# Expert layer of a fused network: every token through all eight experts, or gathered lists of 128 tokens for one expert each

**Profiler page.** How to read it: one execution, slowest core, us unless ns; L and a number is a source line. 1 busy time by engine, 2 the same in 40 slices (tenths; PEclk the granted TensorE clock), 3 DMA queues, 4 the chain that set the end, 5 groups by cost and what they waited for, 6 DMA issues and landing times. The chain is left out here.

```text
span 770.9 us, 12187 instructions
## 1 busy us (share of the span) xinstructions
PE 708.0 (92%) x4588; PEld 557.3 (72%) x4588; DVE 460.8 (60%) x1158; ACT 310.1 (40%) x637; POOL 227.0 (29%) x251
## 2 busy tenths in 40 slices
PE   3999999998988999999999999988998999999997
PEld 2677867577855876687867668756866888888886
DVE  3187769657357755387741465376757465656665
ACT  4565522116424752575421136433734333141320
POOL 4230032123422001120051053322003547465572
PEclk9999999999999999999999999999998999999999
DMA  8522010100000000310000040000000212222001
GB/s 223 139 55 73 1 60 5 38 1 1 1 1 1 1 1 1 101 31 2 2 1 19 23 154 1 1 1 1 1 1 1 107 46 78 77 77 78 0 1 42
DMA packets 15179, 27.98 MB, mean 36 GB/s; under 512 B 3029, under 2 KB 10470, under 8 KB 14097
## 3 DMA queue, kind: packets, MB, share of 16 engines
q1 hardware_dynamic: 14672, 27.04, 11.3%
q0 software_dynamic: 448, 0.17, 0.1%
HBM read 22.92 MB, written 4.27 MB: 35 GB/s over the span
## 5 line engine op out<-in xcount | busy, mean ns | idle before, releaser
L690 PE MATMUL ps<-ident_r 128*128 128x512 f32 x430 | 144.3, 440 | 6.5 <-DVE slots_k_tok L1732 5.0
L539 POOL TENSOR_TENSOR rstd<-veps,half_neg 128x1 f32<-128x1 f32 x57 | 31.0, 551 | 327.4 <-DVE veps L1570 327.4
L1628 DVE TENSOR_REDUCE neg_max<-ps 98x2 fp32r<-98x392 f32 (+3 forms) x168 | 96.1, 577 | 46.4 <-PE ps L1071 16.8
L1272 ACT ACTIVATE shared_work<-ps 128x512 f32<-128x512 f32 (+2 forms) x144 | 75.8, 531 | 75.8 <-PE ps L869 51.3
L690 PEld LDWEIGHTS ps<-ident_r 128*128 128x128 f32 x430 | 76.0, 195 | 22.8 <-DVE slots_k_tok L1732 7.7
L710 PE MATMUL ps<-yP,w_high 128*128 128x512 f32 x288 | 83.0, 397 | 3.2 <-DVE w_low L1875 2.3
L655 POOL TENSOR_TENSOR h_low<-he,h_high 128x512 fp32r<-128x512 f32 x48 | 61.8, 1291 | 66.3 <-DVE h_high L1907 50.0
L1480 ACT ACTIVATE silu<-ps 128x512 f32<-128x512 f32 x48 | 28.7, 598 | 117.4 <-PE ps L710 117.4
L1903 DVE TENSOR_TENSOR he<-ps,silu 128x512 f32<-128x512 f32 x48 | 33.1, 690 | 58.2 <-ACT silu L1480 44.6
L710 PEld LDWEIGHTS ps<-yP,w_high 128*128 128x128 f32 x288 | 53.4, 190 | 16.2 <-issue 3.6
L710 PE MATMUL ps<-yP,w_low 128*128 128x512 f32 x192 | 59.8, 393 | 0.0
(11 more groups left out here) (276 smaller groups left out, 1425.1 us busy)
## 6 DMA issues: line engine op xcount, KB each, us to landing
e_raw<-in_e_gu SPq DMA_DIRECT2D x8, 1152.0 KB, 5.1
e_down<-in_e_down SPq DMA_DIRECT2D x8, 288.0 KB, 5.5
rel_scratch<-shared_rows SPq DMA_DIRECT2D x8, 248.1 KB
x_in<-in_x SPq DMA_DIRECT2D x3, 480.0 KB, 3.2
w_l_wqkv<-in_l_wqkv SPq DMA_DIRECT2D x3, 432.0 KB
w_l_w<-in_l_w SPq DMA_DIRECT2D x2, 576.0 KB, 5.9
shared_k_tok<-in_f_w SPq DMA_DIRECT2D x2, 576.0 KB, 5.0
shared_rows<-rel_scratch SPq DMA_DIRECT2D x16, 64.3 KB
```

What stands on the lines that cost most here:

```text
L539: nc.gpsimd.tensor_tensor(rstd[:, t:t + 1], veps[:, t:t + 1], half_neg[:, t:t + 1], ALU.pow).then_inc(L["rstd"].sem, 1)
L690: mm(ps[:, bank, :], ident_r[:], ident_r[:].unsqueeze(1).to_broadcast([128, 4, 128]), start=True, stop=True)
L1272: nc.scalar.activation(PT[0:rows, u % RING, 0:cols], ps[0:rows, T_BANKS[u % 2], 0:cols], ACT.Exp, scale=-1.0).then_inc(A["ex"].sem, 1)
L1628: last = v.tensor_reduce(neg_max[r, i, 0:n], ps[r, S_BANKS[i % 2], c0:c0 + n * w].rearrange("p (n w) -> p n w", w=w), AX.X, ALU.min)
```

**Timings so far.**

- median of 3 runs: 773.16 us (772.76 to 779.16)
- profiled execution: 773.1 us, span 770.9 us, mean granted TensorE clock 0.989
- PE busy: 708.0 us (92%), 4588 matmuls
- DVE busy: 460.8 us (60%), 1158 instructions
- ACT busy: 310.1 us (40%), 637 instructions
- POOL busy: 227.0 us (29%), 251 instructions
- DMA: 27.98 MB in 15179 packets

**Task.**

```python
logits = jnp.einsum('btd,ed->bte', x, gate_w)
probs = jax.nn.softmax(logits, axis=-1)
selected_probs, selected_idx = jax.lax.top_k(probs, K)      # K = 2
selected_probs = selected_probs / (jnp.sum(selected_probs, axis=-1, keepdims=True) + 1e-08)
a = jnp.einsum('btd,edh->bteh', x, gate_bank)
u = jnp.einsum('btd,edh->bteh', x, up_bank)
h = jax.nn.silu(a) * u
y_all = jnp.einsum('bteh,ehd->bted', h, down_bank)
y_sel = jnp.take_along_axis(y_all, selected_idx[..., None], axis=2)
y = jnp.sum(y_sel * selected_probs[..., None], axis=2)      # then t = t + y
```

**Patch.** The gate's choice becomes a place in a table in DRAM. TensorE counts, with products of ones, how many earlier tokens chose the same expert; GpSimd writes token number and gate to that place with 16 indirect DMAs, each into a table of its own that was zeroed early on. SP reads the tables back and VectorE adds them up. Tables of an expert are cut in lists of 128 slots, at most 23 in all (`LISTS`). Every list gathers its 128 normed rows from DRAM, turns them with TensorE, runs through the weights of its own expert (picked by a register), and is added to the residual rows in DRAM by an indirect DMA with `compute_op=ALU.add`. The last step copies the sums to the output, DRAM to DRAM. All eight experts' weights are split ahead of the first list. In the diff the lines removed are left out where they are the expert stage printed above; common indentation is cut.

```diff
+LISTS = SIDE * SIDE * IMAGES // 128 * 2 + EXPERTS - 1
+ROUTES = EXPERTS * 1024
...
+e_lows = esb("e_lows", [128, EXPERTS, 2 * 2 * EHID + EM * 2 * DIM], F32R)
+w_high = esb("w_high", [128, EXPERTS, 2, 2 * EHID], F32R)
+WLOW = 2 * 2 * EHID
+def down_parts(e):
+    return e_lows[:, e, WLOW:].rearrange("p (m w c) -> p m w c", m=EM, w=2)
+told = esb("told", [64, 2 * 2 * NAT, 256])
...
+expert_of = esb("expert_of", [1, LISTS], I32)
+take, give = esb("take", [128, LISTS], I32), esb("give", [128, LISTS], I32)
...
+route_dram = [nc.dram_tensor(f"routes{j}", [ROUTES, 2], F32).ap() for j in range(PAIRS * NAT * 2)]
+y_dram = nc.dram_tensor("y_rows", [PAIRS * NAT * 128, DIM], F32).ap()
+sum_dram = nc.dram_tensor("sum_rows", [(PAIRS * NAT + 1) * 128, DIM], F32).ap()
...
+        if it == 0:
+            sp.wait_ge(zeros_set, 1)
+            for rows in route_dram:
+                sp.dma_start(rows.rearrange("(q s) w -> q (s w)", q=64), zeros).then_inc(zeros_out, 16)
...
+        if it:
+            sp.wait_ge(*inv_mm.at(it, NAT))
+            sp.wait_ge(*a0["pv"].at(it, 9))
+            for e in range(6):
+                load_expert(e)
+        sp.wait_ge(*xs_saved.at(it, 1))
+        sp.wait_ge(*ys_saved.at(it, 1))
+        r = slice(NAT * 128 * it, NAT * 128 * it + NAT * 128)
+        sp.dma_start(y_dram[r].rearrange("(t p) c -> p t c", p=128), ys[:, it]).then_inc(rows_out, 16)
+        sp.dma_start(sum_dram[r].rearrange("(t p) c -> p t c", p=128), xs[:, it]).then_inc(sums_out, 16)
+        if it == 0:
+            sp.dma_start(sum_dram[PAIRS * NAT * 128:], xs[:, 0, 0]).then_inc(sums_out, 16)
+    for e in range(6, EXPERTS):
+        load_expert(e)
+    sp.wait_ge(told_out[0], 16 * 2 * NAT)
+    for j in range(2 * NAT):
+        sp.dma_start(told[:, j], route_dram[j].rearrange("(q s) w -> q (s w)", q=64)).then_inc(told_in[0], 16)
+    sp.wait_ge(told_out[1], 16 * 2 * NAT)
+    for j in range(2 * NAT):
+        sp.dma_start(told[:, 2 * NAT + j], route_dram[2 * NAT + j].rearrange("(q s) w -> q (s w)", q=64)
+                     ).then_inc(told_in[1], 16)
+    sp.wait_ge(given, 16 * LISTS)
+    sp.dma_start(out.rearrange("a b c -> (a b) c"), sum_dram[0:PAIRS * NAT * 128]).then_inc(done, 16)
...
+        pool.wait_ge(*gate_set.at(it, 1))
+        pool.wait_ge(*placed.at(it, 1))
+        for j in range(2 * NAT):
+            k, t = divmod(j, NAT)
+            nc.gpsimd.indirect_dma_start(
+                route_dram[2 * NAT * it + j][:], bass.IndirectOffsetOnAxis(ap=place_of[:, it, k, t:t + 1], axis=0),
+                parcel[:, it, k, t], None).then_inc(told_out[it], 16)
+    e = EXPERTS - 1
+    pool.wait_ge(cv_high, 2 * e + 2)
+    nc.gpsimd.tensor_tensor(e_lows[:, e, 0:WLOW], e_lows[:, e, 0:WLOW].bitcast(F32),
+                            w_high[:, e].rearrange("p j c -> p (j c)").bitcast(F32), ALU.subtract
+                            ).then_inc(cv_low_pool, 1)
+    pool.wait_ge(cv_low_pool, 1)
+    nc.gpsimd.tensor_tensor(down_parts(e)[:, :, 1], down_parts(e)[:, :, 1].bitcast(F32),
+                            down_parts(e)[:, :, 0].bitcast(F32), ALU.subtract).then_inc(cv_low_pool, 1)
+    pool.wait_ge(cv_low_pool, 2)
+    pool.wait_ge(rows_out, 16 * PAIRS)
+    pool.wait_ge(sums_out, 16 * (PAIRS + 1))
+    pool.wait_ge(lists_set, LISTED)
+    def take_rows(i):
+        if i >= 4:
+            pool.wait_ge(y_mm, i - 3)
+        nc.gpsimd.indirect_dma_start(y_in[:, i % 4], None, y_dram[:],
+                                     bass.IndirectOffsetOnAxis(ap=take[:, i:i + 1], axis=0)
+                                     ).then_inc(y_taken[i % 4], 16)
+    for i in range(4):
+        take_rows(i)
+    for i in range(LISTS):
+        pool.wait_ge(d_out, i + 1)
+        if i >= 1:
+            pool.wait_ge(given, 16 * i)
+        nc.gpsimd.indirect_dma_start(sum_dram[:], bass.IndirectOffsetOnAxis(ap=give[:, i:i + 1], axis=0),
+                                     y_out[:, i % 3], None, compute_op=ALU.add).then_inc(given, 16)
+        if i + 4 < LISTS:
+            take_rows(i + 4)
...
+    def rank(it):
+        pe.wait_ge(*picked_set.at(it, 1))
...
+        earlier = [picks[:, 0]] if it else []
+        for t in range(NAT):
+            last = kloop(ps[:, rank_bank(it), 64 + EXPERTS * t:64 + EXPERTS * t + EXPERTS],
+                         [(ones_b[:], e) for e in earlier + [picked[:, it, u] for u in range(t)]]
+                         + [(before[:], picked[:, it, t])])
+        last.then_inc(ranked.sem, 1)
...
+    rank(PAIRS - 1)
+    for it in range(PAIRS):
+        last = mm(ps[0:EXPERTS, 5, 0:1], picks[:, it], ones_b[:, 0:1], start=it == 0, stop=it == PAIRS - 1)
+    last.then_inc(lists_mm, 1)
+    keep_busy(3, 7)
+    pe.wait_ge(lists_set, STARTS)
+    mm(ps[:, 5, 32:48], starts_b[:].to_broadcast([EXPERTS, 128]), upto_b[:], start=True, stop=True
+       ).then_inc(lists_mm, 1)
+    for share in range(1, 3):
+        keep_busy(8, 7)
+        pe.wait_ge(told_out[1], 16 * 2 * NAT) if share == 2 else None
+    keep_busy(6, 7)
+    pe.wait_ge(lists_set, WHICH)
+    pe.wait_ge(lists_set, ROW)
+    sent = row[:].rearrange("q (s w) -> q s w", w=2)
+    for w in range(2):
+        last = mm(ps[:, 4, 32 * w:32 * w + LISTS], sent[:, :, w], which[:], start=True, stop=True)
+    last.then_inc(lists_mm, 1)
+    keep_busy(10, 7)
+    def turn_rows(i):
+        pe.wait_ge(y_taken[i % 4], 16 * (i // 4 + 1))
+        tp(ps[:, 4, 0:128], y_in[:, i % 4, 0:128], ident[:])
+        tp(ps[0:64, 4, 128:256], y_in[:, i % 4, 128:DIM], ident[:]).then_inc(y_mm, 1)
+    def up(i):
+        pe.wait_ge(y_high, i + 1)
+        pe.wait_ge(y_low, i + 1)
+        if i >= 2:
+            pe.wait_ge(e_he, i - 1)
+        e = pe.value_load(expert_of[0:1, i:i + 1], min_val=0, max_val=EXPERTS - 1)
+        high = [w_high[:, bass.ds(e, 1), j] for j in range(2)]
+        low = [e_lows[:, bass.ds(e, 1), 2 * EHID * j:2 * EHID * j + 2 * EHID] for j in range(2)]
+        steps = [(0, high[0]), (0, low[0]), (1, high[1]), (1, low[1]), (2, high[0])]
+        for n, (chunk, w) in enumerate(steps):
             for half in range(2):
...
+                last = mm(ps[:, 2 * half + i % 2, 0:EHID], yP[:, i % 2, chunk],
+                          w[:, :, EHID * half:EHID * half + EHID], start=n == 0, stop=n == 4)
+        last.then_inc(e_mm, 1)
+        return e
+    def turn_hidden(i):
+        pe.wait_ge(e_he, i + 1)
+        if i >= 1:
+            pe.wait_ge(h_lo, i)
+        for m in range(EM):
+            last = tp(ps[:, 5, 128 * m:128 * m + 128], he[:, i % 2, 128 * m:128 * m + 128], ident[:])
+        last.then_inc(h_mm, 1)
+    def down(i, e):
+        pe.wait_ge(h_hi, i + 1)
+        pe.wait_ge(h_lo, i + 1)
+        if i >= 2:
+            pe.wait_ge(d_out, i - 1)
+        for m in range(EM):
+            w = e_lows[:, bass.ds(e, 1), WLOW + 2 * DIM * m:WLOW + 2 * DIM * m + 2 * DIM]
+            mm(ps[:, 6 + i % 2, 0:2 * DIM], h_high[:, i % 2, 128 * m:128 * m + 128], w,
+               start=m == 0, stop=m == EM - 1, skip_group_check=True)
+            last = mm(ps[:, 6 + i % 2, 0:DIM], h_low[:, i % 2, 128 * m:128 * m + 128], w[:, :, 0:DIM],
+                      start=False, stop=m == EM - 1, skip_group_check=True)
+        last.then_inc(d_mm, 1)
+    pe.wait_ge(lists_set, LISTED)
+    turn_rows(0)
+    for e in range(EXPERTS):
+        pe.wait_ge(cv_high, 2 * e + 2)
+        pe.wait_ge(cv_low_pool, 2) if e == EXPERTS - 1 else pe.wait_ge(cv_low, 2 * e + 2)
+    experts = {}
+    for i in range(LISTS + 2):
+        if i < LISTS:
+            experts[i] = up(i)
+        if i + 1 < LISTS:
+            turn_rows(i + 1)
+        if i >= 2:
+            down(i - 2, experts.pop(i - 2))
+        if 1 <= i <= LISTS:
+            turn_hidden(i - 1)
...
+    for e in range(EXPERTS):
+        act.wait_ge(e_loaded[e // 2], 64)
+        nc.scalar.copy(w_high[:, e].rearrange("p j c -> p (j c)"), e_lows[:, e, 0:WLOW].bitcast(F32)
+                       ).then_inc(cv_high, 1)
+        nc.scalar.copy(down_parts(e)[:, :, 0], down_parts(e)[:, :, 1].bitcast(F32)).then_inc(cv_high, 1)
+    table(ACT.Silu)
+    def rows_high(i):
+        act.wait_ge(y_mm, i + 1)
+        if i >= 2:
+            act.wait_ge(e_mm, i - 1)
+        nc.scalar.copy(yP[:, i % 2, 0], ps[:, 4, 0:128])
+        nc.scalar.copy(yP[0:64, i % 2, 1], ps[0:64, 4, 128:256]).then_inc(y_high, 1)
+    rows_high(0)
+    for i in range(LISTS + 1):
+        if i < LISTS:
+            act.wait_ge(e_mm, i + 1)
+            if i >= 2:
+                act.wait_ge(e_he, i - 1)
+            nc.scalar.activation(silu[:, i % 2], ps[:, i % 2, 0:EHID], ACT.Silu).then_inc(e_silu, 1)
+        if i + 1 < LISTS:
+            rows_high(i + 1)
+        if i >= 1:
+            act.wait_ge(h_mm, i)
+            if i >= 3:
+                act.wait_ge(d_mm, i - 2)
+            nc.scalar.copy(h_high[:, (i - 1) % 2], ps[:, 5, 0:EHID]).then_inc(h_hi, 1)
...
+        if it == 0:
...
```

(190 more changed lines are left out.)

148 lines of the change are left out of this document (44 added, 104 removed).

**Estimate beforehand.** TensorE was taken to bound the old expert stage, GpSimd's adding DMAs the new lists. Sum: 773 - 167 (stage) + 108 (lists) + 30 (head) + 7 (tail) = 751 us, between 722 and 803.

**Effect.** New time over old: 1.092, so slower.

| | before | after |
|---|---|---|
| median | 773.12 us (10 runs) | 845.19 us (10 runs, 842.34 to 850.0) |
| ratio | 1 | 1.092, 95% interval 1.088 to 1.096 |
| span of the profiled execution | 770.9 us | 840.1 us |
| PE busy | 708.0 us | 669.8 us |
| mean granted TensorE clock | 0.989 | 0.903 |

The kernel became 9.2% slower, 72 us, though TensorE is busy for 38 us less. TensorE's rows of the two pages, before first, show where it falls idle. Each digit is the busy share of a fortieth of the span, 19 us before and 21 us after; PEclk is the granted clock of after in tenths.

A forecast was written before the change was run, and what follows sets the result against it.

The forecast's parts named there:

- Stage removed, 167 us: Old expert stage: TensorE-bound, a pair of experts every 41.8 us, 4 x 41.8 = 167 us, all removed by the change.
- Lists, 108 us at 4.7 us each: New expert stage: 23 lists, each paced by GpSimd's adding DMA at 4.7 us, 108 us added.
- TensorE's own work (3.4 us): Per list: ten matmuls of 384 columns 1.7 us, down 0.85, five transposes at 0.16 each; 3.4 us.
- the loop of silu, split of the next rows and products: Per list, around TensorE's work: silu, split of the next rows, then its matmuls, about 4 us by scaled VectorE pieces.
- GpSimd's adding DMAs: Per list: each adding DMA waits for the one before, 4.7 us, expected worse than the other chains.
- Addition in DRAM: Each list's adding DMA: a small GpSimd DMA's 2.1 us landing doubled because addition also reads, plus 0.5 to issue; 4.7 us.
- Head, 30 us more: Ahead of the first list, serial: eight writes at 1 us, three trips of 2.5, some 14 on VectorE; 30 us.
- Tail, 7 us: At the end: landing of the last list plus a DRAM-to-DRAM copy, 7 us added.
- The other side: Slower case: indirect issue 2 us, addition landing after 4, 6.5 us a list, head 35, 798 us; slower by over 1%: 0.25.

**Why the prediction was wrong.**

Forecast were 751 us, within 722 to 803; the kernel took 845.19. It was to be faster and became slower. The sum had four terms, and the traces give each.

- **Stage removed, 167 us.** Right: it lasted 169.8 us, 99% of it with TensorE busy.
- **Lists, 108 us at 4.7 us each.** This step failed, by 82 us: 189.9 us, 8.32 us a list. The forecast took for the period the slowest of three chains: TensorE's own work (3.4 us), the loop of silu, split of the next rows and products (about 4 us), and GpSimd's adding DMAs, each waiting for the one before (4.7 us). It missed the chain that joins them. GpSimd issues the gather of list i + 4 behind the adding DMA of list i, which waits for the results of list i; TensorE waits for that gather ahead of the down product of list i + 1; and the results of i + 1 release the next adding DMA. So 1.6 us of issue, 0.3, 2.7 to 3.6 us to the landing of the gather, the turn, the down product, two VectorE steps and 0.5 us of signalling add up each time, and the four row buffers hide nothing. With the gather moved ahead of the wait in GpSimd's program, and nothing else touched, the kernel took 766.87 us, 78.3 less, and a list 4.53 us, close to the 4.7 that had been forecast, though mostly by another of its chains, so partly by luck: the loop of silu and split, put at about 4 us, took 4.47, with 0.85 us from the end of VectorE's split to the next products for which the forecast had nothing. The adding DMAs come next, with 6 of 23 waiting last for the landing of the one before.
- **Addition in DRAM, estimated at twice 2.1 us with 0.5 to issue.** The period of two adding DMAs back to back at the end is 4.4 to 4.7 us, as estimated, but made up otherwise: 3.5 to 3.6 us from the start of the issue to the landing, where twice 2.1 had been taken, and the rest until the next is issued. A gather landed after 2.7. In the Trainium skill, "DMA: Bandwidth & Descriptors", section "Anatomy of one DMA — SWDGE (gpsimd) path", the fixed cost of some 2 us is mostly the confirmation from the target memory. The trace agrees with a large fixed part: a GpSimd DMA of 2.6 KB landed after 2.1 us and a gather of 98 KB after 2.7.
- **Head, 30 us more.** Mis-sized: 42.9 us more. Named rightly were the indirect writes, the trips and VectorE's work, put at 14 us, of which 13.4 lay in the chain (4.0 for the sum of the second half and 9.35 of subtractions for the weights); ScalarE's copies, named too, were over well before and not in the chain. The writes cost about 1.27 us each and not 1, and the landing of the last one took 4.5 us where 2.5 had been taken. Three steps were put at nothing: a gap of 5.75 us ahead of the eighth write, 4.3 us in which the eight reads are issued one after another, and some 5 us to form the lists and to turn and split the first rows. With the subtractions shrunk to two columns the way from the places to the first gather shortened by 10.1 us. With the second half's trip left out, on top of the gathers ahead, the kernel took 753.56 us.
- **Tail, 7 us.** It grew by 3.9 us.
- **The other side** was given as 798 us with 6.5 us a list, by a slow issue and a slow addition. The direction was the measured one, the mechanism was not: issues of 1.6 and 1.0 us were under the 2 us it assumed and the landing of the addition under its 4, and the loop was slower than the sum of them.

The clock was not in the forecast at all. TensorE ran the ten products of the first list in 3.58 us, where the granted clock was 0.50, the lower of its two levels (1.2 GHz), after a head with long gaps; with the gathers issued ahead later lists ran them in 2.0 us at the upper one (2.4 GHz). With idle products in the gaps of the unchanged order the granted clock of the stage was 0.90 to 0.96 and the kernel took 833.19 us: the clock was worth about 12 us, as only the turn and the down products stand in the loop, and not the gate and up products.

The main cause of the measured outcome, then: routing cost 42.9 us of serial head, and a queue order cost 78 us, more than the whole gain of the sparser work. With the order mended, the stage from the first product at 641.99 us to the last adding DMA at 759.56 lasts 117.6 us, 52 less than the 169.8 before, and the head and the tail take nearly all of that back: 766.87 us against 773.12. The forecast of 751 us would have been 16 us low even so: in that trace the head is 14 us and the stage 10 us over the forecast's terms, while the tail and the stage removed, 3 us each, go the other way.

**What to carry to other kernels.**

Before a period is taken from the slowest engine, follow one round of the loop through every in-order program: a prefetch that is issued behind a wait for a result is no prefetch, however many buffers it has. A stage of sparser work pays its routing ahead of the first product, with every trip through DRAM in full; price that head step by step against what the dense stage hides under its own products. A low clock beside long gaps is first a sign of the wait that makes the gaps; fill them in a run of its own to see what it costs.

**What the hardware showed that was not expected.**

- GpSimd issued seven indirect writes at about 1.27 us each (0.96 us busy and a gap of 0.30), and the eighth only after a gap for which the program has no wait: 9.31 us in the first half and 5.75 us in the second of the changed kernel, 5.83, 4.42 and 4.64 us in the second half with the gathers ahead, with the gaps filled, and with the subtractions shrunk. It came ahead of the eighth write in all nine series of eight in these traces, and with the work on the weights shrunk as well. What is full or awaited there was not tried and stays open.
- VectorE and GpSimd held each other up when both subtracted in SBUF. In the changed kernel a VectorE subtraction of 1536 columns took 1.75 us alone and 5.33 us where GpSimd's own of 3.43 us ran (3.44 alone):

```profile
610.99 5.33 DVE L1997 TENSOR_TENSOR e_lows<-e_lows,w_high 128x1536 fp32r<-128x1536 f32 x1
```

  Right behind it the next two, of 576 columns, took 1.96 us on VectorE (0.75 alone) and 2.81 on GpSimd (1.41 alone). In the kernel with the gathers ahead and without the second half's tables, gathers were issued in 1.8 to 2.0 us while VectorE subtracted, and in 1.0 us elsewhere. In the Trainium skill, "SBUF — State Buffer", section "SBUF: two separate sides", the two engines share a pair of ports as an exclusive lock, held for a whole instruction, when VectorE's has two inputs in SBUF and GpSimd's reads SBUF, as both do here. The trace agrees: the sum 3.43 + 1.75 = 5.18 us is close to the 5.33 measured.
- With the gathers issued ahead TensorE was granted the full clock from 660 to 680 us though busy in only 15.7 of the 20 us, with a gap of 1.08 us in each 4.5 us; in the changed kernel, with one wait for a gather of mostly 2 to 4 us in each 8.3 us, the granted clock was 0.72 in the stage.
